# Half-width column tiles for output and relative bias, the key bias folded into spare weight rows, and a copy moved from ScalarE to VectorE

**Profile.** How to read it: one execution, slowest core, us unless ns; L and a number is a source line. 1 busy time by engine, 2 the same in 40 slices (tenths; PEclk the granted TensorE clock), 3 DMA queues, 4 the chain that set the end, 5 groups by cost and what they waited for, 6 DMA issues and landing times.

```text
span 581.2 us, 20894 instructions; the slowest of 8 cores (575.8 to 581.2 us)
## 1 busy us (share of the span) xinstructions
PE 414.3 (71%) x9046; PEld 343.9 (59%) x7830; DVE 457.9 (79%) x746; ACT 285.9 (49%) x580; POOL 310.3 (53%) x608
## 2 busy tenths in 40 slices
PE   0010000000588999999999999999999999999995
PEld 0000000000256888888888878888887888888874
DVE  2779978889866787887877878788775877888856
ACT  1000000000046767767767766767765677677662
POOL 7000000000048777777777777787786677777741
PEclk9999999999999999999999999999998999999998
DMA  8999999999926687999999987999999788879856
GB/s 253 340 350 346 345 309 347 342 340 338 319 70 151 186 234 198 234 205 240 226 232 241 207 218 181 251 221 227 236 212 245 176 229 211 241 214 224 202 159 191
DMA packets 82868, 140.79 MB, mean 242 GB/s; under 512 B 9682, under 2 KB 59220, under 8 KB 76884
## 3 DMA queue, kind: packets, MB, share of 16 engines
q1 hardware_dynamic: 81648, 138.45, 86.7%
q10 hardware_dynamic: 1124, 1.01, 0.7%
HBM read 76.50 MB, written 25.17 MB: 175 GB/s over the span
## 4 chain that ended last, share of the span: by engine, by line
PE 67%; DMA 16%; DVE 11%; issue 2%; ACT 1%; SPq 1%; POOL 1%; DVEq 0%; POOLq 0%; ACTq 0%
PE ps L724 56%; DMA stat_x<-stat_source 16%; DVE stats L523 8%; PE ps L733 6%; PE ps L847 5%; DVE stats L463 1%; SPq L256 1%; ACT folded_k L676 0%; DVE folded_v L554 0%; ACT folded_v L684 0%; SPq L260 0%; ACT kv L669 0%; ACT scores L690 0%; DVE wkv L432 0%; ACT k_b L644 0%
## 5 line engine op out<-in xcount | busy, mean ns | idle before, releaser
L676 ACT ACTIVATE folded_k<-ps 128x1024 f32<-128x1024 f32 (+1 forms) x128 | 96.8, 808 | 111.3 <-PE ps L724 111.2
L523 DVE BATCH_NORM_STATS2 stats<-stat_x 128x6 f32<-128x512 f32 x192 | 117.1, 676 | 28.4 <-DMA stat_x<-stat_source 28.4
L554 DVE TENSOR_TENSOR folded_v<-ps,folded_v 128x768 f16<-128x768 f32 (+1 forms) x128 | 91.0, 753 | 22.5 <-ACT folded_v L684 22.5
L724 PEld LDWEIGHTS ps<-ph,vw 96*128 96x128 f16 (+1 forms) x2048 | 77.4, 104 | 27.2 <-issue 26.1
L724 PE MATMUL ps<-ph,vw 96*128 96x64 f16 (+1 forms) x2048 | 91.7, 196 | 1.0 <-DVE pl L577 0.8
L724 PE MATMUL ps<-wkv 128*128 128x384 f16 x56 | 12.5, 387 | 109.4 <-DVE stats L523 109.4
L566 DVE TENSOR_REDUCE total<-scores 128x24 f32<-128x384 f32 x64 | 35.4, 553 | 59.6 <-ACT scores L690 59.5
L733 PE MATMUL ps<-pl,vw 96*128 96x64 f16 (+1 forms) x1024 | 82.2, 193 | 0.0
L376 POOL TENSOR_TENSOR rstd<-spread,power 128x2 f32<-128x2 f32 x1 | 0.7, 722 | 148.9 <-DVE spread L537 148.9
L644 ACT ACTIVATE kh_a<-pooled,shift,rstd 128x128 f16<-128x128 f32 x2 | 1.0, 492 | 158.3 <-DVE shift L542 158.2
L724 PE MATMUL ps<-kv,wq 32*128 32x128 f32 x1536 | 75.9, 288 | 2.1 <-DVE folded_v L554 1.3
(11 more groups left out here) (104 smaller groups left out, 962.5 us busy)
## 6 DMA issues: line engine op xcount, KB each, us to landing
stat_x<-stat_source SPq DMA_DIRECT2D x46, 1024.0 KB, 22.0
vw<-folded_v SPq DMA_DIRECT2D x384, 96.0 KB, 4.0
x_buf<-x SPq DMA_DIRECT2D x64, 384.0 KB, 5.6
y<-x_buf SPq DMA_DIRECT2D x63, 384.0 KB, 4.5
stat_x<-stat_source SPq DMA_DIRECT2D x8, 256.0 KB, 19.5
wkv<-Wkv ACTq DMA_DIRECT2D x1, 384.0 KB, 12.0
wq<-Wqt ACTq DMA_DIRECT2D x1, 256.0 KB, 16.0
y<-x_buf SPq DMA_DIRECT2D x1, 256.0 KB, 2.2
```

The costliest lines, as they stand in the source:

```text
L523: last = nc.vector.bn_stats(stats[span][:, at:at + 6], stat_x[k][:, BN * b:BN * b + BN])
L554: nc.vector.tensor_tensor(t[:, heads, 1], view, t[:, heads, 0], ALU.subtract).then_inc(v_fv, 1)
L676: last = nc.scalar.activation(to, given, ACT.Copy)
L724: return nc.tensor.matmul(o, left, right, start=start, stop=stop, skip_group_check=True)
```

**Old kernel.**

| what | value |
|---|---|
| median time of 3 executions | 582.63 us |
| the profiled execution | 582.99 us, span 581.2 us on its slowest core |
| spans of the 8 cores | 575.8 to 581.2 us |
| TensorE matmuls, busy | 414.3 us, 71% of the span |
| VectorE, busy | 457.9 us, 79% |
| ScalarE, busy | 285.9 us, 49% |
| GpSimd, busy | 310.3 us, 53% |
| chain of waits, TensorE's share | 67% |
| stretch 300 to 400 us: TensorE, VectorE, ScalarE, GpSimd busy | 98.86, 80.88, 70.19, 75.58 us |
| the same stretch: granted TensorE clock, DMA share | 1.00, 0.94 |

**Reference program.**

```python
x = jnp.roll(x, (-SHIFT, -SHIFT), axis=(1, 2))                      # x: the normalized input here
xw = x.reshape(b, nh, WS, nw, WS, c).transpose(0, 1, 3, 2, 4, 5)
xd = xw.reshape(b, nh, nw, DP, DR, DP, DR, c).max(axis=(4, 6))
q = (xq @ Wq + bq).reshape(b, nh * nw, NQ, NHEAD, HD)...
k = (xd @ Wk + bk).reshape(b, nh * nw, NK, NHEAD, HD)...
v = (xd @ Wv + bv).reshape(b, nh * nw, NK, NHEAD, HD)...
attn = einsum('hbwpc,hbwqc->hbwpq', q * scale, k) + bias[:, None, None]
attn = where(mask, -inf, attn)
probs = softmax(attn, axis=-1)
out = einsum('hbwpq,hbwqc->hbwpc', probs, v)
out = out @ Wo + bo
out = jnp.roll(out, (SHIFT, SHIFT), axis=(1, 2))
# result: x + out
```

**Change tried.**

- The output of channels 0 to 127 goes into two column tiles of 64 instead of one of 128, in turns.
- The relative bias, and the masks, are written in two column tiles of 64 as well.
- The key bias was one more product with its own weights and rows of ones, for two of the three parts of keys and values. Now it stands, in a high and a low part, in two of the weight rows 64 to 127 of an operand that held a product of low parts there; the rows of the right operand that meet it are ones, and ScalarE writes the other rows of that operand a second time.
- Folded keys of four heads are still copied out of PSUM by ScalarE; those of the other two by VectorE, between the low probabilities and the pooling.

```diff
...
+
+COLUMN_HALVES = slice(0, CB), slice(CB, CA)
...
-        kh_a, kl_a, k_b = (pair(n, [128, NK, WB], F16) for n in ("kh_a", "kl_a", "k_b"))
+        kh_a, kl_a = (pair(n, [128, NK, WB], F16) for n in ("kh_a", "kl_a"))
+        k_b = pair("k_b", [128, 2, NK, WB], F16)
         kv32 = pair("kv32_", [128, KV])
...
                 done(nc.gpsimd.memset(t[CB:ZB, :], 1.0))
-            done(nc.gpsimd.memset(key_bias16[:], 0.0))
+            for t in k_b:
+                done(nc.gpsimd.memset(t[CB:128, 1], 1.0))
             done(nc.gpsimd.memset(out_bias[:], 0.0))
...
                     select(view, [[0, view.shape[1]], [-1, NQ]], -off, 1, ALU.not_equal, fill)
-            done(nc.gpsimd.memset(ones_rows[:], 0.0))
-            for r in (0, 32):
-                done(nc.gpsimd.memset(ones_rows[r:r + 1, :], 1.0))
             done(nc.gpsimd.memset(ones_pairs[:], 0.0))
...
                 k = n % 2
-                nc.gpsimd.tensor_tensor(k_b[k][CB:128], pooled_b[k][0:CB], k_b[k][0:CB], ALU.subtract).then_inc(g_low, 1)
+                nc.gpsimd.tensor_tensor(k_b[k][CB:128, 0], pooled_b[k][0:CB], k_b[k][0:CB, 0], ALU.subtract).then_inc(g_low, 1)
...
                 dve.wait_ge(g_const, 1)
-                done(nc.vector.tensor_copy(key_bias16[0:1], key_bias32[:]))
-                done(nc.vector.tensor_tensor(key_bias16[32:33], key_bias32[:], key_bias16[0:1], ALU.subtract))
+                done(nc.vector.tensor_copy(key_bias16[:], key_bias32[:]))
+                done(nc.vector.memset(wkv16[CB:128, 3], 0.0))
+                done(nc.vector.tensor_copy(wkv16[CB:CB + 1, 3], key_bias16[:]))
+                done(nc.vector.tensor_tensor(wkv16[CB + 32:CB + 33, 3], key_bias32[:], key_bias16[:], ALU.subtract))
                 done(nc.vector.tensor_copy(masks16[:], masks32[:]))
...
                 dve.wait_ge(v_low, 2 * n + 1)
-                nc.vector.tensor_tensor(k_b[n][CB:128], pooled_b[n][0:CB], k_b[n][0:CB], ALU.subtract).then_inc(v_low, 1)
+                nc.vector.tensor_tensor(k_b[n][CB:128, 0], pooled_b[n][0:CB], k_b[n][0:CB, 0], ALU.subtract).then_inc(v_low, 1)
                 dve.wait_ge(v_low, 2 * n + 2)
...
+            def move_folded_keys(n):
+                dve.wait_ge(p_fk, n + 1)
+                if n >= 2:
+                    dve.wait_ge(p_s, n - 1)
+                to, given = folded_key_views(n)[1]
+                nc.vector.tensor_copy(to, given).then_inc(v_fk, 1)
+
...
                         low_probs(j - 2)
+                if inside(j + 1):
+                    move_folded_keys(j + 1)
                 if inside(j + 4):
...
                     own, cols = slice(CB * half, CB * half + CB), slice(WH * half, WH * half + WH)
-                    last = affine(k_b[n][0:CB, :, cols],
-                                  pooled[n][own, :, 0:WH], own, 1)
+                    last = affine(k_b[n][0:CB, :, :, cols],
+                                  pooled[n][own, None, :, 0:WH].to_broadcast([CB, 2, NK, WH]), own, 1)
                 last.then_inc(a_keys, 1)
...
                 nc.scalar.activation(kh_a[k][:], pooled_a[k][:], ACT.Copy)
-                nc.scalar.activation(k_b[k][0:CB], pooled_b[k][0:CB], ACT.Copy).then_inc(a_keys, 1)
+                nc.scalar.activation(k_b[k][0:CB], pooled_b[k][0:CB, None].to_broadcast([CB, 2, NK, WB]),
+                                     ACT.Copy).then_inc(a_keys, 1)
...
                     act.wait_ge(p_s, n - 1)
-                for to, given in folded_key_views(n):
-                    last = nc.scalar.activation(to, given, ACT.Copy)
-                last.then_inc(a_fk, 1)
+                to, given = folded_key_views(n)[0]
+                nc.scalar.activation(to, given, ACT.Copy).then_inc(a_fk, 1)
...
                     pe.wait_ge(v_y, n - 4)
-                operand = [(0, kh_a[k]), (0, kl_a[k]), (1, kh_a[k]), (2, k_b[k]), (3, k_b[k])]
+                operand = [(0, kh_a[k][:]), (0, kl_a[k][:]), (1, kh_a[k][:]), (2, k_b[k][:, 0]), (3, k_b[k][:, 1])]
                 for part in (1, 2, 0):
...
                         times = mm_loaded if step == 1 else mm
-                        last = times(o, wkv16[:, s, cols], t[:], start=first and step == 0,
-                                     stop=part == 1 and step == 4)
-                    if part != 1:
-                        last = mm(o, key_bias16[:, cols], ones_rows[:], stop=True)
+                        last = times(o, wkv16[:, s, cols], t, start=first and step == 0, stop=step == 4)
                 last.then_inc(p_kv, 1)
...
                 pe.wait_ge(a_fk, n + 1)
+                pe.wait_ge(v_fk, n + 1)
                 if n == 0:
...
                 o = of_scores()
-                mm(o, two_ident[:], bias16[:, None, :].to_broadcast([128, WH, HK]), start=True)
+                for half in COLUMN_HALVES:
+                    mm(o[half], two_ident[:, half], bias16[:, None, :].to_broadcast([128, WH, HK]), start=True)
                 if n >= STEPS - BLOCKS:
-                    mm(o, mask_left[:], masks16[:, 0:1].to_broadcast([128, WH, HK]))
+                    for half in COLUMN_HALVES:
+                        mm(o[half], mask_left[:, half], masks16[:, 0:1].to_broadcast([128, WH, HK]))
                 if n % BLOCKS == BLOCKS - 1:
-                    mm(o[:, WH - 1, :], mask_left_last[:], masks16[:, 1])
+                    half = COLUMN_HALVES[1]
+                    mm(o[half, WH - 1, :], mask_left_last[:, half], masks16[:, 1])
...
                 pe.wait_ge(a_fk, n + 1)
+                pe.wait_ge(v_fk, n + 1)
                 o = of_scores()
...
                 at_output = output_at(n)
-                for w in (range(WB) if part == 0 else (0, 4, 1, 5, 2, 6, 3, 7)):
+                if part == 0:
+                    turns = [(w, c, TB + NQ * w, COLUMN_HALVES[c]) for w in range(WB) for c in range(2)]
+                else:
+                    turns = [(w, w // WH, NQ * (w % WH), slice(CA, C)) for w in (0, 4, 1, 5, 2, 6, 3, 7)]
+                for w, c, column, cols in turns:
                     half, g = w // WH, w % WH
-                    if part == 0:
-                        o = acc(at_output + TB + NQ * w, NQ)
-                        first = w == 0
-                    else:
-                        o = acc(at_output + NQ * g, NQ, slice(CB * half, CB * half + CB))
-                        first = g == 0
-                    cols = slice(0, CA) if part == 0 else slice(CA, C)
+                    o = acc(at_output + column, NQ, COLUMN_HALVES[c])
+                    first = w == 0 if part == 0 else g == 0
                     for step, (s, t) in enumerate(((0, ph[k]), (0, pl[k]), (1, ph[k]))):
...
```

More of the change, by code:

```diff
@@ L148, in attention_kernel @@
         key_bias32 = sb("key_bias32", [1, KV])
-        key_bias16 = sb("key_bias16", [128, KV], F16)
+        key_bias16 = sb("key_bias16", [1, KV], F16)
         out_bias32 = sb("out_bias32", [1, C])
@@ L158, in attention_kernel @@
                                                 for n in ("two_ident", "mask_left", "mask_left_last"))
-        ones_rows, ones_pairs = (sb(n, [128, 128], F16) for n in ("ones_rows", "ones_pairs"))
+        ones_pairs = sb("ones_pairs", [128, 128], F16)
         masks32 = sb("masks32", [128, 2, HK])
@@ L202, in attention_kernel @@
         v_pool, v_last, p_last = sem("v_pool"), sem("v_last"), sem("p_last")
-        v_fv, v_max, v_sum, v_inv, v_p, v_y = (
-            sem(n) for n in ("v_fv", "v_max", "v_sum", "v_inv", "v_p", "v_y"))
+        v_fk, v_fv, v_max, v_sum, v_inv, v_p, v_y = (
+            sem(n) for n in ("v_fk", "v_fv", "v_max", "v_sum", "v_inv", "v_p", "v_y"))
         p_kv, p_fk, p_fv, p_s, p_sub, p_t, p_av = (
```

**Forecast.** The prediction took TensorE to bound the kernel: 0.11 us less for key bias, 0.07 us more for output and 0.10 us less for relative bias net 0.14 us a step, 9 us over 64, giving 574 us, range 569 to 581.

**Effect.** New time over old: 1.0346, so slower.

| | before | after |
|---|---|---|
| median time | 585.92 us (582.6 to 599.03, 4 runs) | 604.39 us (598.3 to 625.11, 4 runs) |
| ratio | | 1.0346, 95% interval 1.0303 to 1.0388 |
| profiled execution | 582.99 us | 603.5 us |
| spans of the 8 cores | 575.8 to 581.2 us, mean 577.9 | 589.1 to 601.8 us, mean 593.3 |

The change made the kernel 3.5% slower. The ratio leaves out slow executions, such as the one of 625.11 us, in which one die ran at a lower clock, so it isn't the quotient of the two medians.

What follows compares the result with a forecast made beforehand.

Steps and rivals of the forecast that it cites:

- What leaves TensorE's queue leaves the time, as long as no other engine becomes the later one: Steady state: TensorE, busy 98.86 of 100 us, sets the time; net 0.14 us a step leaves its queue.
- Key bias, 0.11 us a step less for two products: TensorE's keys and values: two key bias products go, each holding the queue 0.055 us, so 0.11 us less a step.
- The copy of two heads' folded keys: ScalarE's 1.51 us copy of folded keys loses about a third, estimated 0.5 us, to VectorE; not among the three terms.
- Output of channels 0 to 127 in tiles of 64, 0.07 us more: TensorE's output: 24 products taking 0.71 us become 48 at 16 ns each, 0.78 us, so 0.07 us more a step.
- Relative bias, 0.10 us less for the change of width: TensorE's relative bias: 0.26 us falls to 0.16 us as the tile width drain goes and two halves run side by side.
- The step without a wait, 0.14 us shorter: TensorE's step of about 6.1 us: the three terms net 0.14 us less a step, 9 us over 64.
- The copy that VectorE took over was to stay hidden in its idle time: VectorE ahead of the sums: 0.75 us idle exceeds the copy, so it stays hidden, apart from about 0.5 us in first steps.
- The rival of the prediction: VectorE hands low folded values over after TensorE wants their banks: step grows 0.2 us, to 595 us; no separate chance given.

**Why the prediction was wrong.**

The prediction was 574 us, from a sum of 9 us that leave TensorE's queue. The kernel took 604.39 us, 3.5% slower than before. The main cause: the 64 wide tiles of the output need 40 more TensorE instructions a step (294.8 recorded in all instead of 257.4), and the packets that bring them, 256 at a time, come late. TensorE stood without an instruction for 18.9 us per core (1.6 us before) and lost more behind that to a lower clock. With the output alone put back into one tile of 128 the kernel took 583.18 us (0.9962 of before). With the 64 wide tiles, of output, bias and masks, as the only part of the change it took 606.82 us (1.0282, interval 1.0182 to 1.0381), with 15.5 us of such waits. With most loads and stores of the changed kernel cut to 64 of 768 columns, which halves the DMA share to 0.46, they were 3.6 us.

Point by point:

- "What leaves TensorE's queue leaves the time, as long as no other engine becomes the later one": this is the step that failed. The queue itself has a supplier. TensorE's instructions are brought by DMA in packets of 16,384 bytes, 77 instead of 67, through engines that data keeps busy for 0.88 of the time. The prediction counted what an instruction costs in the queue, 16 ns, and not what it costs to bring. The sign stood in the page before: it had 20,894 instructions, a queue of instruction packets, a DMA share of 0.94 in the middle stretch, and 2% of the chain under "issue".
- Key bias, 0.11 us a step less for two products: the products of keys and values take 0.85 us instead of 0.96 us of the queue, as forecast. But this shortens the step only together with the copy that moved to VectorE. The kernel with the whole change but that copy and the kernel with the 64 wide tiles alone, which keeps the key bias products, both need 6.06 us for a step without a wait; the changed kernel needs 5.92 us.
- The copy of two heads' folded keys, moved from ScalarE to VectorE, was given no gain of its own. That was a second miss: in the kernel before, TensorE's next product on the banks that ScalarE's copy reads started 0.055 us behind the copy's end, in the median step and in nearly every one (0.40 us in the changed kernel), so TensorE's queue was not the only bound. Moving it is what let the 0.11 us through, and 0.03 us more.
- Output of channels 0 to 127 in tiles of 64, 0.07 us more: measured 0.05 us (0.76 against 0.71 us).
- Relative bias, 0.10 us less for the change of width: measured 0.09 us (0.17 against 0.26 us), so its two halves of 384 columns did run side by side. With a 128 wide bias between two 64 wide parts of the output, and nothing else of the change, a step took 6.29 us, and with a 64 wide bias 6.06 us: two changes of width fewer. The Trainium skill says, in TensorEngine Tiling (Array Packing), section Key Properties, that changing the tiling mode drains TensorE; the traces agree, with 0.10 us a change.
- The step without a wait, 0.14 us shorter: it was 0.20 us shorter, 5.92 against 6.13 us. Over 63 steps that is 12.8 us that were in fact won.
- The copy that VectorE took over was to stay hidden in its idle time: it did. Undoing it alone left the time at 605.61 us. It took 0.68 us against an estimate of 0.5 us, and of VectorE's idle time 0.32 us was left. But VectorE is close behind: once the instruction waits were mostly gone, in the kernel that moves less data, TensorE waited 7.9 us per core for VectorE's low folded values, the wait that the prediction had named as its rival.
- The rival of the prediction, 595 us because VectorE hands over the low folded values too late, pointed to the right side for a reason that the trace of the changed kernel doesn't show: 0.1 us of such waits.

The account, as means of the 8 cores over 63 steps: 388.7 us before, 403.7 us after, 15.0 us more. Shorter steps give 63 x (5.923 - 6.126) = -12.8 us. Issue waits give 18.9 - 1.6 = 17.3 us. The time at half clock grew from 0.9 to 8.1 us, of which half is lost, 3.6 us. That leaves 6.9 us (15.0 + 12.8 - 17.3 - 3.6). They too go with the waits: steps with neither a wait nor half clock exceed the step without a wait by 2.1 us in sum, hardly more than before (1.9 us). The profile counts a wait from the modelled end of the last matmul, which lies some 0.2 us behind the point at which the next one would have started. Counted from start to start, less the usual distance between the same two instructions, the issue waits hold 23.9 us (2.2 us before), which takes in 4.4 of the 6.9 us; 2.5 us stay unexplained. The slowest core makes the time, and it was the one with the longest waits: 22.8 us of them, and 23.9 us at half clock in its 63 steps.

The Trainium skill says, in Runtime: NRT & Kernel Launch, section Instruction fetch mechanics, that instructions come in blocks of 16 KiB, 256 instructions each, over a DMA queue of the engine's own, and that crossing a block costs a tail bump, "mostly hidden". The trace agrees on the blocks (packets of 16,384 bytes, and a boundary every 256 instructions) and not on the cost: at 49.8 recorded instructions per microsecond in a step without a wait, beside a DMA share of 0.88, it was 18.9 us of waits; at 42.0 it was 1.6 us, and there it was mostly hidden.

What stays open. All 184 of these waits on the 8 cores stand at the boundary of a block of 256 instructions, and one packet is moved between two boundaries. So what has to fit into the time of a block is known: the delay from a boundary to the packet's start (median 2.0 us, before 1.3 us, with less data 1.1 us), its 1.4 us, and at least 1.2 us more until TensorE goes on. What sets the delay is not. It went down with the data, but the kernels before and after have the same DMA share of 0.88 and differ in it. With the output 128 wide and the rest of the change the rate was 42.7 per microsecond, close to the 42.0 of before, and the waits were 5.2 against 1.6 us; its DMA share was 0.92 against 0.88, which fits, but no run separates it. When a packet is asked for, the trace doesn't show, only when it starts.

**What to carry to other kernels.**

Count the instructions of a TensorE queue per microsecond, not only their cost in the queue: where a trace has "issue" waits or a full DMA beside an instruction queue, a change that splits matmuls into smaller ones at equal column time can lose more than it frees. Ask of each part of a change what it adds to the instruction stream: here the removal of the key bias products took four away, the moved copy added none, and the split of the output added 40 a step. Before pricing what leaves a queue, look at what the other engines finish just ahead of its next instruction, even where no wait is listed: here ScalarE's copy would have kept the 0.11 us. And when a wait goes away, look at which is next: here it was VectorE, 0.32 us behind.

**What the runs showed of the hardware.**

- TensorE's instructions came in packets of 16,384 bytes, one for each 256 instructions. Every issue wait between 190 and 560 us, 671 on the 8 cores of all eight kernels, stood at the boundary of such a block. A packet took 1.4 us (median) whether the DMA share was 0.46 or 0.88.
- After an issue wait TensorE resumed about 1.5 us after its instruction packet had landed, on every core: the medians of the cores lie between 1.4 and 1.7 us in all kernels that had such waits regularly.
- A wait of some 2 us costs more than itself: after 2.4 us nearly idle the granted clock was at its lower level for 6.8 us.
- A matmul of two columns with the weights already loaded took about 25 ns in the queue, while one of 64 columns in alternating 64 wide tiles took 16 ns with its share of the weight loads.
- A change between 128 and 64 wide tiles cost 0.10 us on either side of one product of 384 columns.
